# Part of the routing moved into the work before it, in two places of a six-layer MoE and attention kernel

## The chip, the cores and the metric

The kernel runs on one core of a Trainium2 chip. What counts is the device time of one execution in microseconds (us); the time before is a median of three runs.

## The reference

A residual stream `x` of 16 x 256 = 4096 tokens with 128 features goes through six layers, each behind a layer norm without weights:

- top-1 MoE: `h = relu(x W_fc[e])^2`, output `h W_proj[e]`, for the one of 8 experts (hidden size 512) with the largest logit; added with factor 0.5
- attention with 8 heads of 128 dimensions over latent keys and values, causal, in batches of 256 tokens
- top-1 MoE again, with the same weights
- top-4 MoE: softmax over 32 experts, the four largest weights renormalised, each expert `silu(x G_e) * (x U_e)` times `D_e` (hidden size 128), and a shared expert of the same form with hidden size 512 for all tokens; added with factor 0.5
- attention with 16 heads of 8 dimensions, rotary embedding, 4 key heads, no mask
- top-4 MoE again, with the same weights

Routing is discrete, so logits are computed from halves of each number (`product3`: three 16-bit matmuls for one product of 32 bits).

## The kernel before

All 4096 tokens stay on the chip as 32 tiles of 128 tokens (`X`, one tile is 128 partitions by 128 columns). The tiles form eight groups of four (`NG`, `GT`), and two halves (called part 0 and part 1, `q` in the code) of 16 tiles. Five engines run programs of their own, written out by hand in each engine's order, and meet at semaphores: TensorE (PE), VectorE (DVE), ScalarE (ACT), GpSimd (POOL) and SyncE (SP). A `Signal` counts what has been done; `Chain` (L360) makes one DVE instruction wait for the one before it. `each_phase` (L2045) runs the list of layers `moe0, attn0, moe0, moe1, attn1, moe1`, numbered 0 to 5.

**Normalising.** `statistics` (L372) takes a tile's mean and variance, `ln_scales` (L383) turns these into a mean and a factor for many tiles at once (a chain of some 20 short DVE instructions), `ln_center` (L406) writes the four normalised tiles of a group into `XN`, `ln_transpose` (L414) turns them on PE, `ln_half` (ACT, L423) and `ln_rest` (DVE, L429) store the upper and the lower halves of the result in `XT`, and `ln_logits` (L435) multiplies these with the router's weights into a PSUM bank. `ln_vector`, `ln_scalar` and `ln_tensor` (L445 to L475) do all eight groups in a row.

**Routing.** `route_part` (L500), for 16 tiles: the largest values and their indices of each token, one-hot masks of the chosen experts, two matmuls over these (positions inside each expert and totals, `route_tensor`, L477), the slots' row numbers `ROW` (L581), the table of each block's expert `BTAB` (L584), and for the top-4 layer the weights of the four experts. It is almost all one DVE chain of some 90 instructions; the routing buffers lie in a shared scratch area. `route_vector` (L491) runs part 0, then part 1.

**Sending out.** `dispatch_pool` (L627) issues one indirect DMA on POOL for each tile and choice (L636), 64 for one half of the top-4 layer; it writes the tile's rows from `XN` to the slots of their experts in memory. `keep_step` (L620) paces it in pieces ("chunks") of eight DMAs: in the first half a chunk above 3 waits for the shared expert's hidden tiles, `sh_h(4 (chunk - 3))`; in the second half a chunk above 2 waits for the hidden tiles of the experts, `bl_h(3 (chunk - 2))`. SP's `blocks_sync` (L765) loads the slots block by block once the whole first half is sent.

**The top-4 layer.** PE starts the shared expert's first half (`shared_tensor`, L653: 16 hidden tiles of 9 matmuls each, with sums and transposes) when both parts' `BTAB` are there. Then the experts' blocks follow (matmuls at L904, L929, L943, DVE at L1018 to L1032, ACT at L977 to L996), 24 steps for each half, and then the shared expert's second half. At the end POOL gathers the results (L1127) and DVE adds them.

**The top-1 layer's end.** `combine_vector`, `combine_tensor` and `combine_scalar` (L1206, L1268, L1260) add the gathered results two groups at a time and at once normalise and score these groups for the next layer.

**The second attention (`attn1`).** It works on one tile in each "turn"; a turn has stages of several tiles at once (tile `c + 5` is rotated, tile `c + 4` packed by POOL, tile `c + 2` scored and its row maxima taken by four DVE reduces L1987, tile `c` exponentiated on ACT, tile `c - 1` multiplied with values, tile `c - 3` added to `X` at L1997 and its statistics taken). `tile_turns` (L1719) writes the first eight and the last eight turns out and runs 24 in a loop of eight. Its end is followed by the whole normalising and routing of phase 5.

## Time and profile before

| | |
|---|---|
| median of 3 runs | 2070.59 us (2065.9 to 2072.24) |
| profiled execution | 2072.99 us, span 2071.2 us |
| mean granted TensorE clock | 0.786 of full speed |
| busy: PE, DVE, POOL, ACT | 60%, 53%, 39%, 33% of the span |
| DMA | 150.14 MB, mean 72 GB/s |
| indirect DMAs out (L636) | 320, 324.9 us busy |
| indirect DMAs back (L1127) | 320, 304.7 us busy |

The span is from the first to the last instruction of the profiled execution; the device time is a little longer. No engine is busy for the whole time: the layers have different limits, and an average over them says little. In the views below `L636` is line 636 of the kernel, `out<-in` are the tiles an instruction writes and reads, and `[9.71 <-DVE BTAB L584]` behind an instruction says that its engine was idle for 9.71 us before it and what ended this.

### The profile page before, as it was taken

To read this page: it belongs to the slowest core of one execution; us is meant where nothing else is said; L and a number is where in the kernel's file an instruction comes from. 1 tells how busy PE (TensorE), PEld (TensorE's weight loads), DVE (VectorE), ACT (ScalarE), POOL (GpSimd) and SP (SyncE) were. 2 spreads that over 40 slices of the span, in tenths; PEclk is the share of its full clock that TensorE was granted. 3 is DMA by queue.
4 is the path that set the end of the run, shared out by engine and by line. 5 is a ranking of instruction groups with operands and counts; after the bars stand their busy time and mean duration, and the time that the engine had idled before them with its cause. 6 is when DMAs were issued, how large, how long until landed. Compare 5 with 4: busy or idle time off the path is not lost.

```text
span 2071.2 us, 32854 instructions
## 1 busy us (share of the span) xinstructions
PE 1240.3 (60%) x10937; PEld 877.5 (42%) x10969; DVE 1091.3 (53%) x2771; ACT 676.4 (33%) x1039; POOL 798.4 (39%) x989
## 2 busy tenths in 40 slices
PE   2297488862971355675643448888851637846644
PEld 1297456641960124565531214444430226745511
DVE  6545567773468612343553657877668213425414
ACT  2243356740530112332320126666610113413201
POOL 0723235525131764424346322221105654152373
PEclk9998789965985676896876758999855868878876
DMA  6432134401220112343321000000001124433321
GB/s 234 144 88 82 30 128 165 137 2 56 81 59 9 48 65 93 122 130 105 119 65 45 23 11 2 1 0 0 1 1 35 45 94 126 138 96 118 103 58 43
DMA packets 100381, 150.14 MB, mean 72 GB/s; under 512 B 21553, under 2 KB 54961, under 8 KB 99249
## 3 DMA queue, kind: packets, MB, share of 16 engines
q1 hardware_dynamic: 59056, 75.30, 11.6%
q0 software_dynamic: 20480, 41.98, 6.8%
q10 hardware_dynamic: 20736, 31.47, 4.4%
q8 instruction: 62, 1.02, 0.2%
q14 instruction: 47, 0.38, 0.1%
HBM read 74.16 MB, written 74.45 MB: 72 GB/s over the span
## 4 chain that ended last, share of the span: by engine, by line
PE 36%; DVE 19%; another core or an unknown queue 18%; issue 16%; ACT 5%; SPq 3%; DMA 2%; ACTq 1%; DVEq 0%; POOL 0%; POOLq 0%
PE PS L301 4%; PE PS L303 4%; PE PS L943 4%; PE PS L302 4%; PE PS L856 3%; PE PS L929 2%; PE PS L1815 2%; DVE AREA L1987 2%; PE PS L904 2%; SPq L1372 2%; PE PS L1802 1%; PE PS L1790 1%; DVE XN L410 1%; DVE STAT L374 1%
## 5 line engine op out<-in xcount | busy, mean ns | idle before, releaser
L636 POOL DMA_INDIRECT slots_top<-XN,ROW x320 | 324.9, 1015 | 430.8 <-DVE ROW L581 230.8
L1127 POOL DMA_INDIRECT AREA<-results_top,ROW x320 | 304.7, 952 | 469.5 <-DMA results_top<-AREA 240.3
L943 PE MATMUL PS<-WD,AREA 128*128 x768 | 116.0, 299 | 118.9 <-DVE AREA L1018 109.2
L1987 DVE TENSOR_REDUCE AREA<-PS 128x4 f32<-128x1024 f32 x128 | 156.8, 1225 | 40.2 <-PE PS L1790 38.1
L1907 ACT ACTIVATE AREA<-PS,AREA 128x1024 f32<-128x1024 f32 x128 | 142.9, 1117 | 91.3 <-PE PS L1802 89.1
L943 PEld LDWEIGHTS PS<-WD,AREA 128*128 128x128 f32 x768 | 104.5, 211 | 128.9 <-DVE AREA L1018 99.9
L1032 DVE SCALAR_TENSOR_TENSOR AREA<-PS,AREA 128x512 f32<-128x512 f32 x96 | 66.3, 691 | 140.7 <-ACT AREA L996 105.5
L751 DVE SCALAR_TENSOR_TENSOR AREA<-PS,AREA 128x512 f32<-128x512 f32 x64 | 43.9, 691 | 178.7 <-ACT AREA L721 93.9
L301 PE MATMUL PS<-WGU,AREA 128*128 x384 | 116.4, 303 | 30.7 <-issue 15.4
L1018 DVE COPY AREA<-PS 128x512 f32<-128x512 f32 x96 | 66.3, 690 | 121.3 <-remote 87.5
L1021 DVE TENSOR_TENSOR AREA<-PS,AREA 128x512 f16<-128x512 f32 x96 | 66.0, 690 | 119.9 <-ACT AREA L985 62.0
L420 PE MATMUL PS<-IDF,XN 128*128 128x128 f32 x192 | 49.4, 414 | 129.9 <-DVE XN L410 105.1
L1405 POOL TENSOR_TENSOR AREA<-AREA 128x1536 f16<-128x1536 f32 x32 | 92.9, 2905 | 84.8 <-ACT AREA L1620 84.8
L985 ACT ACTIVATE AREA<-PS 128x512 f16<-128x512 f32 x96 | 57.1, 597 | 201.9 <-remote 131.4
L303 PE MATMUL PS<-WGU,AREA 128*128 x384 | 115.2, 300 | 7.4 <-issue 7.2
L302 PE MATMUL PS<-WGU,AREA 128*128 x384 | 116.0, 302 | 3.4 <-issue 3.4
L929 PE MATMUL PS<-IDF,AREA 128*128 128x128 f32 x384 | 69.1, 310 | 68.5 <-DVE AREA L1021 49.9
L856 PE MATMUL PS<-PJ,AREA 128*128 x768 | 102.2, 288 | 10.6 <-DVE AREA L1095 8.4
L996 ACT ACTIVATE AREA<-PS 128x512 f32<-128x512 f32 x96 | 57.3, 597 | 153.4 <-remote 91.4
L721 ACT ACTIVATE AREA<-PS 128x512 f32<-128x512 f32 x64 | 38.1, 598 | 207.0 <-remote 105.2
L1095 DVE SCALAR_TENSOR_TENSOR AREA<-PS,AREA 128x1024 f32<-128x1024 f32 x48 | 58.8, 1224 | 78.7 <-ACT AREA L1067 62.1
L856 PEld LDWEIGHTS PS<-PJ,AREA 128*128 128x128 f32 x768 | 94.1, 199 | 13.1 <-DVE AREA L1095 10.2
(264 smaller groups left out, 3329.1 us busy)
## 6 DMA issues: line engine op xcount, KB each, us to landing
AREA<-slots_top SPq DMA_DIRECT2D x96, 256.0 KB
results_top<-AREA ACTq DMA_DIRECT2D x96, 256.0 KB
slots_top<-ZERO SPq DMA_DIRECT2D x24, 512.0 KB, 3.4
AREA<-slots_top SPq DMA_DIRECT2D x48, 128.0 KB
results_top<-AREA ACTq DMA_DIRECT2D x48, 128.0 KB
AREA<-query_rows SPq DMA_DIRECT2D x48, 128.0 KB, 2.8
slots_top<-XN,ROW POOLq DMA_INDIRECT x320
AREA<-results_top,ROW POOLq DMA_INDIRECT x320
```

The lines of the kernel that those rows point to most:

```text
L301: nc.tensor.matmul(psum, lhs[0], rhs[0], start=start, stop=False, **kw)
L302: nc.tensor.matmul(psum, lhs[0], rhs[1], start=False, stop=False, **kw)
L303: return nc.tensor.matmul(psum, lhs[1], rhs[0], start=False, stop=stop, **kw)
L636: nc.gpsimd.indirect_dma_start(out=L.xs[q], out_offset=bass.IndirectOffsetOnAxis(ap=ROW[:, n:n + 1], axis=0), in_=XN[:, t * D:(t + 1) * D] ...
L856: ins = nc.tensor.matmul(banks(6 + v)[:, j * D:(j + 1) * D], HF[:, v, hc:hc + P], w, start=c == 0, stop=c == L.HC - 1)
L929: ins = nc.tensor.transpose(banks(u % 2)[:, j * P:(j + 1) * P], HF[:, u % 2, j * P:(j + 1) * P], IDF[:, :])
L943: ins = nc.tensor.matmul(banks(6 + v)[:, j * D:(j + 1) * D], HF[:, v, 4 * P + j * P:4 * P + (j + 1) * P], w, start=True, stop=True)
L1018: nc.vector.tensor_copy(HF[:, v, 4 * P:8 * P], banks(v)).then_inc(bl_hc.sem, 1)
L1127: nc.gpsimd.indirect_dma_start(out=slots[L.tag][u][:, c * D:(c + 1) * D], out_offset=None, in_=L.ys[g * GT // L.tiles], in_offset=bass.Ind ...
L1405: nc.gpsimd.tensor_tensor(PB0[1][:, u % 2, :], PF[:, u % 2, :], PB0[0][:, u % 2, :], ALU.subtract).then_inc(a_plo.sem, 1)
L1907: nc.scalar.activation(PF1[c % 2][:, g, :], banks(4, 2), ACT.Exp, bias=LNSP[:, 0:1], scale=SCALE1).then_inc(b_exp.sem, 1)
L1987: nc.vector.reduce_max(by_group(MX[:, c % 2, :], g), PS[:, 2:4, :].rearrange("p b (r k) -> p b r k", k=256), axis=AX.X).then_inc(b_max.sem, 1)
```

## The change

Two edits share the new pieces.

In the second attention, while the tiles are worked on, DVE does in short steps what phase 5 would do first: the scales, the centering and the lower halves for groups 0 to 3, and the whole routing of part 0, up to four steps behind each of the four reduces of a turn (`between`), from turn 15 on. PE gets the transposes in turns 17 to 20, the logits in turn 21, the totals and the positions in turns 23 and 24, all in PSUM bank 7, which the attention's value transposes use too; `route_ahead_read` makes PE wait until DVE has read the bank. ACT gets four upper halves and two exponentials. The top-4 routing has buffers of its own (in the space of the top-1 layer's down weights `PJ`), and each layer its own `ROW`. The turns are no longer a loop. POOL sends all 64 DMAs of the first half right behind its last pack, without `keep_step`. After the attention only groups 4 to 7 are normalised, part 0 needs only its block table, and part 1 is routed.

In the end of the top-1 layer ahead of a top-4 layer (phase 2), part 0 is routed as soon as groups 0 to 3 are scored, ahead of the work on groups 4 to 7. `keep_step` now holds chunks above 4 of the first half, on `sh_h(4 (chunk - 4))`.

The functions that normalise and route became generators, so that they can be run in steps. The core of the diff:

```diff
-        ROW = sb("ROW", [P, NT * 4], I32)
+        ROWS = {L.tag: sb("ROW" + L.tag, [P, NT * L.K], I32) for L in (L0, L1)}
...
         def keep_step(pool, q, chunk):
 
-            if q == 0 and chunk > 3:
-                pool.wait_ge(*sh_h.at(SC * (chunk - 3)))
+            if q == 0 and chunk > 4:
+                pool.wait_ge(*sh_h.at(SC * (chunk - 4)))
             if q == 1 and chunk > 2:
                 pool.wait_ge(*bl_h.at(3 * (chunk - 2)))
 
-        def dispatch_pool(pool, L):
+        def dispatch_pool(pool, L, sent_ahead):
...
-                if L is L1 and n % 8 == 0:
+                if L is L1 and n % 8 == 0 and (q == 1 or not sent_ahead):
                     keep_step(pool, q, n // 8 % 8)
...
+                    if nxt == "moe1" and g + 2 == NG // 2:
+                        dve.wait_ge(*bl_dn.at(L0.steps))
+                        ahead(L0, 1)
+                        route_vector(dve, L1, [0])
+                        ahead(L0, -1)
...
+                if nxt == "moe1" and g + 2 == NG // 2:
+                    pe.wait_ge(*bl_y.at(L0.steps))
+                    ahead(L0, 1)
+                    route_tensor(pe, L1, [0])
+                    ahead(L0, -1)
...
         def tile_turns(eng, turn):
 
-            for c in range(-5, 3):
+            for c in range(-5, NT + 3):
                 turn(0, c)
-            with eng.Fori(0, (NT - 8) // 8) as i:
-                for c in range(3, 11):
-                    turn(i, c)
-            for c in range(NT - 5, NT + 3):
-                turn(0, c)
+
+        SLOT_STEPS = (4, 4, 4, 4)
+        TURNED = {17: 0, 18: 1, 19: 2, 20: 3}
+        SCORED, TOTALS, POSITIONS, STEPS_TO_TOTALS = 21, 23, 24, 8
+
+        def route_ahead(dve, ln_link):
+
+            rt_link = Chain(dve, rt_step)
+            yield 15
+            dve.wait_ge(*ln_stat.at(12))
+            yield from ln_scales(ln_link, 0, 12)
+            for g in range(3):
+                yield from centered(dve, g)
+            yield 18
+            ln_rest(dve, 0, 7, 1)
+            yield 19
+            ln_rest(dve, 1, 7, 1)
+            yield
+            dve.wait_ge(*ln_stat.at(16))
+            yield from ln_scales(ln_link, 12, 16)
+            yield 20
+            ln_rest(dve, 2, 7, 1)
+            yield
+            yield from centered(dve, 3)
+            yield 21
+            ln_rest(dve, 3, 7, 1)
+            yield 22
+            dve.wait_ge(*bias_loaded.at(16))
+            dve.wait_ge(*logits.at(NG // 2))
+            yield from route_part(dve, L1, 0, rt_link, banks(7), (TOTALS + 1, POSITIONS + 1))
+
+        def route_ahead_tensor(pe, c):
+
+            if c in TURNED:
+                pe.wait_ge(*b_on.at(c - 1))
+                ln_transpose(pe, TURNED[c], 7, 1)
+            if c == SCORED:
+                pe.wait_ge(*b_on.at(c - 1))
+                for g in range(NG // 2):
+                    ln_logits(pe, L1, g, 7)
...
+        def route_ahead_read(pe, c):
+
+            if c in TURNED:
+                pe.wait_ge(*ln_xt.at(TURNED[c] + 1))
+            if c == SCORED:
+                pe.wait_ge(*rt_step.at(1))
+            if c == TOTALS:
+                pe.wait_ge(*rt_step.at(STEPS_TO_TOTALS))
+            if c == POSITIONS:
+                pe.wait_ge(*rt_read.at(1))
...
+        def first_group(n):
+
+            return NG // 2 if n > 0 and phases[n - 1] == "attn1" else 0
```

## Rows read from the trace of the kernel before

**Rows 1.** Page, part 3 (a DMA queue) and part 4 (chain by engine)

```profile
q8 instruction: 62, 1.02, 0.2%
...
PE 36%; DVE 19%; another core or an unknown queue 18%; issue 16%; ACT 5%; SPq 3%; DMA 2%; ACTq 1%; DVEq 0%; POOL 0%; POOLq 0%
```

**Rows 2.** Windows, 1469 to 1652 us: length, busy (x count), clock, DMA share, GB/s

```profile
1469.40:1518.20 48.80, 40.17 (x377) 19.08 (x369) 21.80 (x47) 25.54 (x34) 0.00 (x0) 0.78 0.00 1
1518.20:1538.20 20.00, 11.16 (x116) 9.03 (x116) 16.86 (x60) 4.78 (x8) 0.00 (x0) 0.50 0.01 2
1568.30:1596.90 28.60, 1.41 (x3) 0.22 (x4) 25.83 (x91) 0.78 (x2) 22.51 (x21) 0.50 0.14 48
1596.90:1623.70 26.80, 17.77 (x56) 6.46 (x56) 5.98 (x13) 4.91 (x8) 17.90 (x19) 0.75 0.14 48
1623.70:1652.00 28.30, 25.45 (x88) 11.61 (x88) 8.89 (x13) 7.89 (x14) 18.49 (x20) 0.90 0.12 42
```

**Rows 3.** Windows over runs of indirect DMAs (POOL's count), and one behind them

```profile
609.40:628.60 19.20, 5.53 (x63) 4.16 (x64) 12.96 (x49) 2.07 (x4) 14.90 (x15) 0.50 0.18 48
672.90:726.40 53.50, 18.08 (x59) 6.53 (x59) 33.15 (x109) 5.64 (x9) 41.62 (x40) 0.66 0.14 48
743.70:794.20 50.50, 20.12 (x76) 10.99 (x74) 6.20 (x9) 4.67 (x8) 38.40 (x40) 0.68 0.25 82
808.40:818.20 9.80, 5.70 (x50) 4.92 (x47) 2.95 (x5) 2.39 (x4) 7.66 (x8) 0.93 0.37 128
1637.80:1688.10 50.30, 20.34 (x80) 10.73 (x77) 5.91 (x9) 4.67 (x8) 38.39 (x40) 0.72 0.25 82
1702.35:1712.50 10.15, 7.38 (x58) 6.49 (x57) 3.31 (x5) 2.40 (x5) 7.68 (x8) 0.93 0.48 149
1965.30:2025.10 59.80, 23.05 (x70) 9.52 (x71) 11.64 (x28) 4.86 (x9) 45.47 (x48) 0.71 0.24 65
```

**Rows 4.** Timeline, ACT, behind two of POOL's runs

```profile
729.71 0.60 ACT L721 ACTIVATE AREA<-PS 128x512 f32<-128x512 f32 x1 [10.68 <-remote]
...
1694.14 0.60 ACT L996 ACTIVATE AREA<-PS 128x512 f32<-128x512 f32 x1 [24.59 <-remote]
```

**Rows 5.** Timeline, DVE: start, duration, instruction

```profile
617.24 0.69 DVE L432 TENSOR_TENSOR XT<-PS,XT 128x512 f16<-128x512 f32 x1 [0.74 <-issue]
...
644.39 0.68 DVE L512 SCALAR_TENSOR_TENSOR AREA<-PS,BIAS 128x512 f32<-128x512 f32 x1
...
671.83 0.23 DVE L581 TENSOR_TENSOR ROW<-DSI 128x64 int32<-128x64 int32 x1
...
702.56 0.23 DVE L581 TENSOR_TENSOR ROW<-DSI 128x64 int32<-128x64 int32 x1
...
1518.29 0.21 DVE L386 TENSOR_TENSOR TMPS<-STAT 128x32 f32<-128x32 f32 x1
...
1522.21 2.14 DVE L410 TENSOR_SCALAR XN<-X,MEAN,RSTD 128x128 f32<-128x128 f32 x8
1525.29 0.69 DVE L432 TENSOR_TENSOR XT<-PS,XT 128x512 f16<-128x512 f32 x1 [0.94 <-ACT XT L426]
```

**Rows 6.** Groups by line, DVE, 1300 to 1450 us (17 turns)

```profile
L1987 DVE TENSOR_REDUCE AREA<-PS 128x4 f32<-128x1024 f32 x69 | 84.5, 1225 | 16.8 <-PE PS L1790 15.3
...
L1997 DVE SCALAR_TENSOR_TENSOR X<-PS,X 128x128 f32 x17 | 5.0, 292 | 12.7 <-PE PS L1884 12.7
```

**Rows 7.** Timeline, POOL

```profile
672.89 1.00 POOL L636 DMA_INDIRECT slots_top<-XN,ROW  x1 [44.32 <-DVE ROW L581]
...
1468.93 0.43 POOL L1769 TENSOR_TENSOR AREA<-AREA 128x128 f16<-128x128 f32 x1
...
1702.35 0.96 POOL L636 DMA_INDIRECT slots_top<-XN,ROW  x1 [14.20 <-DVE AREA L1032]
```

**Rows 8.** Timeline, PE, the shared expert's start in phase 3

```profile
703.09 0.58 PE L301 MATMUL PS<-XT,SG 128*128 128x512 f16 x1 [9.71 <-DVE BTAB L584]
```

More of the change, by code:

```diff
@@ L532, in route_part @@
                                               IF[:, tq, k].unsqueeze(1).to_broadcast([P, E, TQ]), ALU.is_equal)
-            link(ins)
+                if k < K - 1:
+                    yield
+            yield from link(ins)
             if K == 1:
@@ L541, in route_part @@
-            pos, tot = banks(4)[:, :ET], banks(6)[:, :ET]
+            if beside:
+                yield beside[0]
+                dve.wait_ge(*rt_tot.at(q + 1))
+                tot = LG[:, :ET]
+                yield from link(nc.vector.tensor_copy(tot, banks(7)[:, :ET]))
+                pos = banks(7)[:, :ET]
+            else:
+                dve.wait_ge(*rt_pos.at(q + 1))
+                pos, tot = banks(4)[:, :ET], banks(6)[:, :ET]
             one = ONES[:, 0:1]
-            link(nc.vector.tensor_tensor_scan(CUM[:, :ET], one.to_broadcast([P, ET]), tot, 0.0,
+            yield from link(nc.vector.tensor_tensor_scan(CUM[:, :ET], one.to_broadcast([P, ET]), tot, 0.0,
@@ L552, in route_part @@
-            link(nc.vector.tensor_scalar(NBE[:, :E], NBE[:, :E], -ROUND, None, ALU.add))
-            link(nc.vector.tensor_tensor_scan(BEND[:, :E], one.to_broadcast([P, E]), NBE[:, :E], 0.0,
+            yield from link(nc.vector.tensor_copy(CNT[:, 1:E + 1], et(CUM)[:, :, TQ - 1]))
+            yield from link(nc.vector.tensor_tensor(SLOT[:, :ET], CUM[:, :ET], tot, ALU.subtract))
+            yield from link(nc.vector.tensor_tensor(NBE[:, :E], CNT[:, 1:E + 1], CNT[:, 0:E], ALU.subtract))
+            yield from link(nc.vector.tensor_scalar(NBE[:, :E], NBE[:, :E], 1.0 / P, 0.5 - 0.5 / P, ALU.mult, ALU.add))
@@ L554, in route_part @@
+            yield from link(nc.vector.tensor_scalar(NBE[:, :E], NBE[:, :E], ROUND, None, ALU.add))
+            yield from link(nc.vector.tensor_scalar(NBE[:, :E], NBE[:, :E], -ROUND, None, ALU.add))
+            yield from link(nc.vector.tensor_tensor_scan(BEND[:, :E], one.to_broadcast([P, E]), NBE[:, :E], 0.0,
                                               ALU.mult, ALU.add))
-            link(nc.vector.tensor_tensor(ADJ[:, :E], BEND[:, :E], NBE[:, :E], ALU.subtract))
-            link(nc.vector.scalar_tensor_tensor(out=ADJ[:, :E], in0=ADJ[:, :E], scalar=float(P), in1=CNT[:, 0:E],
+            yield from link(nc.vector.tensor_tensor(ADJ[:, :E], BEND[:, :E], NBE[:, :E], ALU.subtract))
@@ L562, in route_part @@
             nc.vector.tensor_scalar(BEX[:, :], BEX[:, :], float(E - 1), float(L.HC * P), ALU.min, ALU.mult
                                     ).then_inc(rt_bex.sem, 1)
-            link(nc.vector.tensor_tensor(SLOT[:, :ET], SLOT[:, :ET], pos, ALU.add))
-            link(nc.vector.tensor_tensor(et(SLOT), et(SLOT), ADJ[:, :E].unsqueeze(2).to_broadcast([P, E, TQ]),
+            if beside:
+                yield beside[1]
+                dve.wait_ge(*rt_pos.at(q + 1))
+                nc.vector.tensor_tensor(SLOT[:, :ET], SLOT[:, :ET], pos, ALU.add).then_inc(rt_read.sem, 1)
+                dve.wait_ge(*rt_read.at(q + 1))
+            else:
+                yield from link(nc.vector.tensor_tensor(SLOT[:, :ET], SLOT[:, :ET], pos, ALU.add))
@@ L566, in route_part @@
+            yield from link(nc.vector.tensor_tensor(et(SLOT), et(SLOT), ADJ[:, :E].unsqueeze(2).to_broadcast([P, E, TQ]),
                                          ALU.add))
@@ L1944, in attn1_scalar, with attn1_vector, between @@
             tile_turns(act, turn)
-        def attn1_vector(dve, last):
+        def attn1_vector(dve, last, k, ln_link):
+            ln_base(k)
+            ahead_steps, due = route_ahead(dve, ln_link), [NT]
+            due[0] = next(ahead_steps)
+            def between(c, n):
+                for _ in range(n):
+                    if due[0] > c:
+                        return
+                    due[0] = max(due[0], next(ahead_steps, NT + 9) or 0)
             dve.wait_ge(*b_whi.at(1))
```

268 lines of the change are left out of this document (166 added, 102 removed).

## The prediction

> **What bounds the kernel now.** I read the page first, and in it the chain that ended last [rows 1]: TensorE (PE) holds 36% of it and VectorE (DVE) 19%, but 34% is filed under "another core or an unknown queue" and "issue", time in which nothing that the profile shows was waited for. So idle time must be read stretch by stretch. I then cut the end of the second attention and the opening of the MoE after it into windows [rows 2]. The reader is to see three stages there. Until 1518.2 PE is the bound (40.2 of 48.8 us busy). From 1518.2 to 1596.9 only DVE works: PE has 116 matmuls in the first 20 us and 3 in the last 28.6. That stretch of 78.7 us is what the change attacks. From 1596.9 the shared expert runs: 56 matmuls in 26.8 us while GpSimd (POOL) sends out rows, then 88 in 28.3 us.
>
> The third view is POOL's and the engines' timelines. Around a long unbroken run of indirect DMAs PE gets little done, whatever the length of the run: 76 matmuls in 50.5 us, 80 in 50.3 us, 70 in 59.8 us [rows 3]. The engine that waits on PE is then let go some us after the run's last issue: of two runs of 40 that end at 726.4 and 1688.1 [rows 3], ACT starts 3.3 and 6.0 us behind, after 10.7 and 24.6 us of idle that ends with "remote" [rows 4]. The DMA engines are busy for 0.14 to 0.25 of these stretches, so they are not full. DVE's own chain, in contrast, was 25.8 of 28.6 us busy inside a run [rows 2]. That is the fact on which my forecast turns, because the change makes one run of 64 DMAs and puts it over the end of the attention, where PE is the bound.
>
> **Part 1: work put into the attention.** Two sets of scales at 3.9 us each (1518.29 to 1522.21), 16 centerings at 2.14/8, four rests at 0.69 plus up to 0.94 of wait, and part 0 of the routing, about 30 (the two ROWs of the top-4 routing before stand 671.8 and 702.6, 30.7 apart, some 1 of it waiting for PE) [rows 5]: 7.8 + 4.3 + 6.5 + 30 = 48.6 us of DVE. DVE's slack there is 16.8 + 12.7 us over 17 turns [rows 6], 1.74 a turn, and the steps fill twelve turns (15 to 26): 20.9 at most. Some steps are longer than one turn's slack, so I take 17, and the attention grows by 31 us (28 if all slack serves, 49 if none does). PE's added work is some 66 matmuls, under half of the 11.2 us of [rows 2], ACT's four copies and two exponentials; both lie beside DVE. The PE waits that guard the shared bank stand ahead of the value transposes of a turn; behind them on PE queue the scores for the next reduce, which DVE waits for. What they wait for is DVE's own step of the turn before, so by then it is done, and I add nothing; a step that runs late costs at most the 1.6 us of a rest (0.69 + 0.94), for eight such waits 13, and that is inside the bound that no slack serves. Unrolling the turns I cost at nothing: a turn takes 8.8 us in the loop (150 us for 17 [rows 6]), the loop comes round every eight turns, three times in all, and no engine stands there longer than a turn's slack of 1.74; so the bound is 5 us either way.
>
> **Part 2: the dispatch over the attention's end.** POOL's last pack ends 1469.4 [rows 7]; with part 1, 1500.4. There the 64 DMAs start; one takes (50.3 - 1.0)/39 = 1.265 us [rows 3], so 81 us, to 1581.4, without a wait of their own. What is left of the attention from that pack is 377 matmuls in 48.8 us [rows 2]. If PE passes what it does in the longest run (70 in 59.8 us, 1.17 per us), it does 95 of them in the run; released 3.3 us after it, at 1584.7, it needs (377 - 95)/377 x 48.8 = 36.5 more: the attention ends 1621.2 instead of 1518.2. No row has the attention under such a run, so the price is bounded: from nothing (PE keeps its pace, 1549.2) to all of it (48.8 from 1584.7, 1633.5). I take the value by the long runs, since this is the longest one.
>
> **Part 3: what is saved behind it.** Of the 78.7 us go part 0 (30) and half of the groups' normalising (8 of the 16 us from 1522.2 to 1538.2), and 0.3 for the block table comes: 41.0. The shared expert starts at 1662.2 (before: 1596.9). Part 1 of the routing then lets POOL send: 24 DMAs of the second half are free, 30.4 us, in which PE does the 56 matmuls that it did before under 19 DMAs [rows 2], and release is 3.3 later, 1695.9; the other 88 take 28.3 [rows 2], 1724.2. The first three steps of the experts (72 matmuls in the trace up to POOL's wait) go at 58 in 10.15 us [rows 3]: 12.6, 1736.8. In the kernel before, POOL's wait on the third step ends at 1702.35 [rows 7], and behind it nothing differs. This block costs **+34.4 us**.
>
> **Part 4: the same in the top-1 layer's end.** Part 0 of the routing moves ahead of the last four groups: it starts when the rest of group 3 is done, 617.24 + 0.69, and its ROW comes 27.7 later (644.39 to 672.06) [rows 5], 645.6. POOL's first DMA was 0.8 behind ROW at 672.89 [rows 7]; now 646.4, and 40 free ones end at 697.0. DVE does the same work in another order, so the shared expert starts at 703.1 as before [rows 8], now with no run over it. Its steps take nine matmuls each, 2.9 us (28.3/88 x 9), so hidden tile 4 comes at 712.8 (30 matmuls, 24 of its own and six ahead for the next, at 0.32), 8 and 12 at 724.4 and 736.0. Behind the last, POOL has 8 + 24 DMAs, 40.5 us: 776.5. Before, this run ended at 794.2 [rows 3]. **-17.7 us**. It needs the last groups' 64 matmuls (transposes and logits) to pass inside the 50 us run; the nearest row has 63 in 19.2 us under 15 DMAs [rows 3]. Moving keep_step's threshold by one chunk is in these numbers; alone it is worth nothing.
>
> **The sum.** The profiled execution took 2072.99 us, span 2071.2, which is 2.4 above the median of the runs. 2072.99 + 34.4 - 17.7 = 2089.7, and 2.4 less: **2087.3 us**.
>
> **The Trainium skill on this.** The page "DMA: Bandwidth & Descriptors", section "Queues, rings and completion order", says that a DMA engine takes turns between its queue rows packet by packet. By that rule POOL's queue could not hold back another's transfers for long, and this trace agrees so far as its engines are idle for over 0.75 of each run; it does not say why PE stops. If nothing but DMA traffic could link the two engines, the time would be that of rival 1.
>
> In the long runs PE passes 59 to 80 matmuls, whatever their length [rows 3]: a number, rather than a pace. The page "Runtime: NRT & Kernel Launch", section "Instruction fetch mechanics", says that an engine's code is streamed in by a DMA queue of its own, in blocks of 16 KiB, mostly hidden. By that, a run that held this queue would stop PE after a number of instructions: 75 instead of 95 matmuls pass, (377 - 75)/377 x 48.8 = 39.1 are left, and the sum is 2.6 higher. The 62 fetch packets of queue 8 take 0.2% of the DMA engines [rows 1], so no row here shows a fetch that costs time, and my sum leaves it out.
>
> **Rivals.**
> *Rival 1 (the faster side): the run does not hold back the attention.* PE's few matmuls in the runs may be owed to what else was late there: in all of them PE waits on DVE, ACT or a load at some step, and the run may only lie beside it. Then the attention ends 1549.2, the shared expert starts 1590.2, and 33.7 + 28.3 + 12.6 put POOL's third wait at 1664.8: -37.5. With -17.7: 2070.6 - 55.2 = **2015.4**. For it: DVE chains pass unharmed [rows 2], and 63 matmuls passed in 19.2 us under 15 DMAs [rows 3], against 116 in 20 us with no run [rows 2]. Against it: ACT's two idles that end just behind a run [rows 4].
>
> *Rival 2: PE keeps the pace that it has in the short runs,* 50 matmuls in 9.8 us under 8 DMAs [rows 3]. The attention's 377 then take 73.9, to 1574.3; shared 1615.3; third wait 1689.9: -12.5. With -17.7: **2040.4**. Against it: the pace of the longer runs is a quarter of that.
>
> *Rival 3 (slower still): the first block's run holds the last groups' logits.* As forecast, but in part 4 the 64 matmuls do not pass in the 50 us; they come 3.3 behind 697.0, and part 1's ROW 27.7 later at 728.0. The shared expert starts 24.9 later, the run ends 801.4 instead of 794.2: +7.2. It decides as soon as PE passes fewer than 64 matmuls; the long runs passed 70 to 80, one of 40 only 59 [rows 3]. 34.4 + 7.2: **2112.2**.
>
> **How the numbers follow.** Forecast 0.36: the rows with 40 to 48 DMAs all point to it. Rival 1 0.24, rival 2 0.16, rival 3 0.24. About 0.3% (6 us) is what a measurement of this kernel can tell from no change. The forecast's own range, by the bounds of part 1 (28 to 49) and of part 2 (all of the 48.8 left over), is 2084 to 2118, and if the run passes twice the matmuls it ends 12 us lower, so 0.08 of it lies within 6 us of before. Faster 0.40 (rivals 1 and 2), same 0.08, slower 0.52. As both signs hold much of the chance, the range goes from rival 1 to rival 3 with a few us more, into which the forecast's upper bound falls: 2013 to 2117. Outside is no more than the far halves of rivals 1 and 3.
>
> **What would show it.** Right: an unbroken row of 64 DMAs from about 1500 over the attention's end; in it a window with some 95 matmuls where before 377 took 48.8 us; an attention end some 3 us or more behind the last issue; long idles of ACT or DVE that end with "remote" or "issue". Turns 15 to 26 at 11 to 12 us instead of 9 show part 1. A first DMA of the block at 646 and the run before the experts ending near 776 show part 4. Wrong: if the attention's matmuls in the run go on at 7 per us (rival 1), or if the run before the experts ends behind 794 (rival 3); or if turns 15 to 26 keep their length, in which case every figure of the last block falls by up to 31 us.

## The result, and the profile after

The changed kernel takes 2135.06 us (median of 10 runs, 2130.51 to 2142.55), the kernel before 2067.02 us in as many runs. The ratio is 1.0329, 95% interval 1.0306 to 1.0351: 3.3% slower, 68 us. I had forecast slower by 17 us, with a range that ended at 2117. The sign was right, the size and the range were not.

The profiled execution of the changed kernel has a span of 2142.1 us. The chain that ended last has the same engines as before [rows 1], but 4 points more of it lie under an unknown queue:

```profile
PE 35%; another core or an unknown queue 22%; DVE 21%; issue 13%; ACT 5%; SPq 2%; DMA 2%; ACTq 0%; DVEq 0%; POOL 0%; POOLq 0%
```

The windows of the changed kernel over the two places of the change (columns as in [rows 2]) answer to [rows 2, 3]:

```profile
662.30:718.60 56.30, 5.37 (x40) 3.65 (x40) 19.14 (x83) 1.21 (x3) 38.45 (x40) 0.50 0.14 47
...
1533.30:1614.10 80.80, 12.21 (x107) 5.22 (x105) 7.00 (x11) 5.99 (x8) 61.56 (x64) 0.55 0.15 51
1614.10:1658.30 44.20, 26.50 (x263) 12.59 (x263) 14.60 (x36) 19.65 (x26) 0.02 (x1) 0.77 0.01 3
1658.30:1703.60 45.30, 9.26 (x73) 5.51 (x73) 37.63 (x137) 3.16 (x6) 3.13 (x4) 0.50 0.03 8
```

The second line is the run of 64 DMAs over the attention's end: PE gets 107 matmuls in 80.8 us, where 377 took 48.8 before. The first is the run of 40 in the top-1 layer's end, with 40 matmuls in 56 us. POOL's timeline gives the dates (against 672.89, 1468.93 and 1702.35 in [rows 7]; 808.40 in [rows 3]):

```profile
662.27 1.00 POOL L705 DMA_INDIRECT slots_top<-XN,ROWtop  x1 [31.58 <-DVE ROWtop L649]
...
842.31 0.96 POOL L705 DMA_INDIRECT slots_top<-XN,ROWtop  x1 [15.44 <-DVE AREA L1101]
...
1532.60 0.43 POOL L1913 TENSOR_TENSOR AREA<-AREA 128x128 f16<-128x128 f32 x1
1533.35 1.04 POOL L705 DMA_INDIRECT slots_top<-XN,ROWtop  x1 [0.32 <-issue]
...
1771.56 0.96 POOL L705 DMA_INDIRECT slots_top<-XN,ROWtop  x1 [41.94 <-DVE AREA L1101]
```

POOL's first wait on the experts' third step ends at 842.3 in phase 3, where it was 808.4: 34 us of the 68 are lost by there, where I had forecast a gain of 18. (Some 3 of the 34 are older: POOL's last sixteen gathers in the top-1 layer's end begin at 609.8 in this trace and at 607.0 in that of before.) In phase 5 it ends at 1771.6 against 1702.35, so 35 us more are lost there, where I had forecast 34.

**Where phase 3 lost its time.** The timeline of DVE, ACT and PE in the changed kernel:

```profile
633.70 0.69 DVE L560 SCALAR_TENSOR_TENSOR PJ<-PS,BIAS 128x512 f32<-128x512 f32 x1 [11.59 <-remote]
...
718.58 0.60 ACT L458 ACTIVATE XT<-PS 128x512 f16<-128x512 f32 x1 [43.97 <-remote]
...
748.61 0.23 DVE L649 TENSOR_TENSOR ROWtop<-DSI 128x64 int32<-128x64 int32 x1
...
751.41 0.58 PE L311 MATMUL PS<-XT,SG 128*128 128x512 f16 x1 [11.97 <-DVE BTAB L543]
```

Here "remote" means that the profile finds no instruction that ended the wait. The routing's first step stood 11.6 us, until 3 us behind the end (630.7) of the gathers that POOL was still issuing. The upper half of group 6 then stood 44 us, until 6 us behind the end (712.6) of the run of 40. So part 1 was routed 46 us later than before, and the shared expert started at 751.4 instead of 703.1 [rows 8].

**What is late is PE's increment, not PE.** An engine tells another that a step is done by raising a semaphore (an increment). The same view inside the run over the attention:

```profile
1540.54 0.39 PE L1935 MATMUL PS<-AREA 32*128 32x256 f16 x4 [1.15 <-DVE AREA L2147]
1558.24 0.61 PE L1935 MATMUL PS<-AREA 32*128 32x256 f16 x4 [5.82 <-DVE AREA L2147]
...
1556.87 1.23 DVE L2147 TENSOR_REDUCE AREA<-PS 128x4 f32<-128x1024 f32 x1 [16.13 <-remote]
...
1590.50 1.23 DVE L2147 TENSOR_REDUCE AREA<-PS 128x4 f32<-128x1024 f32 x1 [24.80 <-remote]
1622.00 0.29 DVE L2158 SCALAR_TENSOR_TENSOR X<-PS,X 128x128 f32<-128x128 f32 x1 [30.28 <-remote]
...
1623.43 1.12 ACT L2056 ACTIVATE AREA<-PS,AREA 128x1024 f32<-128x1024 f32 x1 [43.02 <-remote]
```

PE has multiplied the scores by 1540.9, and DVE, which waits for them, reduces them at 1556.9; the next scores are done at 1558.9 and reduced at 1590.5. PE itself starts 0.1 us behind what it waits for (1558.24, where the reduce of 1556.87 has ended at 1558.10). The trace's semaphore records say the same. End of the matmul that carries an increment, and when the increment was seen:

```
L1947  ends 1539.39  seen 1550.53      L1985  ends 1541.27  seen 1565.25
L1935  ends 1540.93  seen 1556.85      L2013  ends 1541.38  seen 1568.05
L1947  ends 1552.42  seen 1579.28      L1935  ends 1558.85  seen 1590.48
L2032  ends 1569.20  seen 1621.98      L1947  ends 1581.17  seen 1623.41
```

Until the run starts, at 1533.35, the lag is 0.01 to 0.05 us. Inside the run it grows to 60 (L1973, ended 1560.91, seen 1620.58), the increments arrive in the order of their matmuls, and the last ones come together from 1620 to 1624, 6 to 10 us behind the end of the run (1614.1). The same records, where the trace has all of them, tell it of other runs: over the attention's end the lag is at most 0.02 us in `b_held` of part 2, which has no DMA there, and at most 0.43 us in `b_landed_each` of part 4, which has one every 2.5 us.

### The profile page after: what moved, and what is told of

Same layout as the page of the kernel before. It is cut to its first block, busy times and chain, and to the rows that moved or that the text cites. A ratio compares the mean times of both kernels' runs of the same rounds, so it can differ in the third digit from the quotient of the medians.

```text
span 2142.1 us, 32278 instructions
## 1 busy us (share of the span) xinstructions
PE 1238.3 (58%) x10937; PEld 874.7 (41%) x10969; DVE 1092.9 (51%) x2810; ACT 675.7 (32%) x1039; POOL 793.2 (37%) x989
## 3 DMA queue, kind: packets, MB, share of 16 engines
q1 hardware_dynamic: 59056, 75.30, 11.2%
## 4 chain that ended last, share of the span: by engine, by line
PE 35%; another core or an unknown queue 22%; DVE 21%; issue 13%; ACT 5%; SPq 2%; DMA 2%; ACTq 0%; DVEq 0%; POOL 0%; POOLq 0%
PE PS L311 4%; PE PS L313 4%; PE PS L1012 4%; PE PS L312 4%; PE PS L925 3%; DVE AREA L2147 2%; PE PS L998 2%; PE PS L973 2%; PE PS L1960 2%; DVE XN L431 1%; SPq L1453 1%; PE PS L1947 1%; PE PS L1935 1%; PE PS L738 1%
## 5 line engine op out<-in xcount | busy, mean ns | idle before, releaser
L705 POOL DMA_INDIRECT slots_top<-XN,ROWtop x320 | 320.1, 1000 | 475.7 <-DVE ROWtop L649 206.2
L1196 POOL DMA_INDIRECT AREA<-results_top,ROWtop x320 | 304.0, 950 | 471.8 <-DMA results_top<-AREA 245.9
L311 PE MATMUL PS<-WGU,AREA 128*128 x384 | 114.9, 299 | 23.8 <-DVE AREA L1090 17.5
L312 PE MATMUL PS<-WGU,AREA 128*128 x384 | 114.4, 298 | 8.0 <-issue 7.9
L313 PE MATMUL PS<-WGU,AREA 128*128 x384 | 114.0, 297 | 8.3 <-issue 8.3
L684 POOL TENSOR_TENSOR SPARE<-HALFNEG 1x1 f32<-1x1 f32 x64 | 11.8, 184 | 231.2 <-DVE AREA L2124 231.2
```

Of the source, the lines that this page charges most:

```text
L311: nc.tensor.matmul(psum, lhs[0], rhs[0], start=start, stop=False, **kw)
L312: nc.tensor.matmul(psum, lhs[0], rhs[1], start=False, stop=False, **kw)
L313: return nc.tensor.matmul(psum, lhs[1], rhs[0], start=False, stop=stop, **kw)
L705: nc.gpsimd.indirect_dma_start(out=L.xs[q], out_offset=bass.IndirectOffsetOnAxis(ap=ROWS[L.tag][:, n:n + 1], axis=0), in_=XN[:, t * D:(t + ...
L1196: nc.gpsimd.indirect_dma_start(out=slots[L.tag][u][:, c * D:(c + 1) * D], out_offset=None, in_=L.ys[g * GT // L.tiles], in_offset=bass.Ind ...
```

## The experiments

A ratio is the time of a run's kernel over that of the kernel before on the same chip, with its 95% interval in brackets. The chips differ (medians of before 2044 to 2073), so I compare ratios across chips and not times. Stages are compared by the length of the attention, from the first to the last tile added to `X`: 258.2 us before, 365.5 in the changed kernel.

**1. The two halves alone.** `b_only` takes out the three blocks in the top-1 layer's end and restores the threshold; `a_only` keeps these and takes the routing out of the attention, whose turns stay unrolled.

```diff
# b_only, at three places, and the threshold back to 3
-                    if nxt == "moe1" and g + 2 == NG // 2:
+                    if False:
# a_only, with the calls of route_ahead's parts taken out of the turns
-            return NG // 2 if n > 0 and phases[n - 1] == "attn1" else 0
+            return 0
```

> Only the half of the change in the second attention; the top-1 layer's end and the chunk threshold are as before. Theory (POOL's run of indirect DMAs delays PE's semaphore increments wherever it lies): the two halves of the change add up; in the changed kernel's trace the last block slipped by 69.3 - 32.7 = 36.6 us, so 2067 + 36 = 2103 us. Rival (the time went into the unrolled turns and longer code, everywhere from there on): the attention's turns 0 to 14 are longer than the 8.8 us of before, and the sum comes near the changed kernel's, 2135.

> Only the half in the top-1 layer's end, with the threshold of four chunks and the unrolled turns, without any routing in the attention. Theory: the last 64 matmuls' increments are held until some 6 us behind the run of 40, part 1 comes 27 us later, and the attention starts 32.7 later as in the changed kernel: 2067 + 33 = 2100 us. My prediction's part 4 had 2067 - 18 = 2049. Rival (the loss comes of the unrolled turns): the first turn of the attention starts within 5 us of before's, 1259.

`b_only`: 1.0196 (1.0141 to 1.0252), +40 us. `a_only`: 1.0191 (1.0132 to 1.0251), +39 us. Together they are 79, and not the 68 of the whole. Some 12 us of `a_only`'s 39 are not lost in the top-1 layer's end: there is no dispatch over its attention, so the moved threshold of `keep_step` acts in phase 5 too, and POOL sends 48 DMAs without a pause instead of 40. From its first DMA there (1582.56) to the end of its wait on the third step are 148.1 us, where before had 135.7 (1566.68 to 1702.35); the line is

```profile
1730.66 0.96 POOL L705 DMA_INDIRECT slots_top<-XN,ROWtop  x1 [24.36 <-DVE AREA L1101]
```

In phase 3 `a_only` took 29 us longer than before from the first of these gathers (594.8) to the third step (825.4). In `b_only` nothing is displaced by the other half, so it can be read against my dates directly:

```profile
1500.80:1581.40 80.60, 12.24 (x107) 5.17 (x104) 6.92 (x11) 5.98 (x8) 61.35 (x64) 0.55 0.15 52
1581.40:1628.50 47.10, 30.12 (x263) 13.70 (x263) 14.51 (x36) 19.71 (x26) 0.00 (x0) 0.68 0.01 3
```

I had the run from 1500.4 to 1581.4 with 95 matmuls and the end of the attention at 1621. In `a_only`, with its turns unrolled, the first tile is added at 1273 and the last at 1533: 260 us against 258.2. Unrolling costs nothing that counts, and that rival falls. ACT stood in `a_only` as in the changed kernel, until 6.0 us behind the end of the run of 40 (697.6):

```profile
703.66 1.08 ACT L458 ACTIVATE XT<-PS 128x512 f16<-128x512 f32 x2 [43.96 <-remote]
```

**2. The routing in the attention, without the run over it.**

```diff
+                if n == 0 and sent_ahead:
+                    pool.wait_ge(*logits.at(NG))
-                if L is L1 and n % 8 == 0 and (q == 1 or not sent_ahead):
+                if L is L1 and n % 8 == 0:
```

> b_only, but POOL sends nothing of the first half until the logits of group 7 are there, and keep_step is as before. Theory: the attention ends 31 us later (1549) and no longer 107; the part of 45.4 us behind it (as in the changed kernel) puts the shared expert's start at 1595, before 1597, and POOL starts at 1562 against 1567: 2067 - 2 to -5, 2063 us. Rival (the routing's steps in the attention cost PE more than DVE's 31): shared start behind 1600, over 2070.

0.9957 (0.9906 to 1.0008): 9 us less by the ratio, with an interval that just reaches no change. The attention takes 288.5 us, 30 more than before; that is DVE's routing, forecast as 31. These 30 us are not spread over the twelve turns as I had it: five turns near the end take 11.2 to 15.2 us each, some 20 us more than in before. The other 81 us of `b_only`'s 369.6 are the run's.

**3. The run in bunches of four.**

```diff
+                if sent_ahead and n % 4 == 0 and n < 32:
+                    pool.wait_ge(b_oadd.sem, 25 + n // 4)
+                if sent_ahead and n == 32:
+                    pool.wait_ge(*logits.at(NG))
```

> b_only, but POOL sends four DMAs behind each of the last eight tiles of the attention (32 in all) and the other 32 when group 7's logits are there, without keep_step. Theory (increments are late only in a run and catch up behind it): bunches of 5 us cost the attention at most 10 us; then the shared expert starts at 1595 to 1605 and has under it a run of 6 + 24 DMAs: POOL's third wait ends at 1677 to 1687 instead of 1702: 2067 - 25 to -15, 2047 us. Rival (each DMA costs the attention the same whether bunched or not, 76 us for 64): 32 of them cost 38, the third wait ends at 1715, 2080.

0.9967 (0.9914 to 1.002), 7 us less where 20 were forecast. The attention takes 295.3 us: bunches of four (26 of the 32 DMAs start before its end) cost it 7 us, where 64 in a run cost 81. The rest met the second half's DMAs in one run of 56 over the shared expert, and POOL's wait on the third step ended 44.6 us behind it. That is at 1686.1, inside the forecast of 1677 to 1687 and 16 us before the kernel before's; why the whole gained only 7 is not shown:

```profile
1686.09 0.96 POOL L709 DMA_INDIRECT slots_top<-XN,ROWtop  x1 [44.58 <-DVE AREA L1105]
```

`b_bunched` puts the second half's DMAs in bunches too (behind every third hidden tile, then every one and a half steps).

```diff
+                if sent_ahead and q == 1 and n % 4 == 0:
+                    k = (n - 64) // 4
+                    if k < 5:
+                        pool.wait_ge(*sh_h.at(2 + 3 * k))
+                    else:
+                        pool.wait_ge(*bl_h.at(1 + 3 * (k - 5) // 2))
```

> b_four_per_turn, and the second half's DMAs go in bunches of four too: five bunches on every third hidden tile of the shared expert, eleven on every one and a half steps of the experts. b_four_per_turn lost its gain to the run of 56 over the shared expert. Theory (a bunch of four costs PE 1 us, a run costs its length): shared start at 1600, its end at 1655, the third step at 1668 instead of 1702, 2067 - 34 = 2033 us. Rival (bunches behind hidden tiles are as dear as a run): third step at 1686 or later, 2060.

0.9814 (0.9758 to 0.9869): 38 us less, near the 34 forecast, though a run of 40 (1543.9 to 1597.6) still stood in its trace. The same idea in the kernel before, as `before_bunched` (24 free, then four behind every one and a half hidden tiles):

```diff
+                if L is L1 and n % 4 == 0:
+                    k = n // 4 % 16
+                    if q == 0 and k > 5:
+                        pool.wait_ge(*sh_h.at(1 + 3 * (k - 6) // 2))
+                    if q == 1:
+                        pool.wait_ge(*bl_h.at(1 + 5 * k // 4))
```

> The kernel before with keep_step alone changed, in both top-4 layers: 24 free DMAs, then bunches of four behind every one and a half hidden tiles of the shared expert, and the second half in bunches of four behind every one and a quarter steps of the experts. Theory: the 40 DMAs over the shared expert cost it 10 to 15 us instead of some 46 for all of its 64, the third step comes 20 to 30 us earlier in each layer, 2067 - 50 = 2017 us (2000 to 2045). Rival (the cost is by DMA, not by run): 2067.

0.9868 (0.9813 to 0.9923), 27 us of the 50 forecast. Right behind the 24 free DMAs its timeline has another 24 without a pause (701.5 to 731.5): when the waits of several bunches are already met, pacing by hidden tiles makes no gap.

**4. What breaks the hold.** Three variants of `b_only`'s run of 64: with a wait for each DMA's landing; with 64 of the 128 rows in each DMA (the others are left out); with two fills of a scratch tile between DMAs and no wait for a DMA.

```diff
+                if sent_ahead and n < 64:
+                    pool.wait_ge(*dp_sent[q].at(16 * (n + 1)))
...
+                p = P // 2 if sent_ahead and n < 64 else P
...
+                if sent_ahead and q == 0:
+                    for half in range(2):
+                        nc.gpsimd.memset(GAP[:, :], 0.0).then_inc(gap_done.sem, 1)
+                        pool.wait_ge(gap_done.sem, 2 * n + half + 1)
```

> b_only, but in the run of 64 over the attention's end POOL waits for each DMA to land before it issues the next. Theory A (PE's increments are held up only while indirect DMAs follow each other without a gap): the attention ends at about 1545 to 1560 instead of 1628, the DMAs take over 3 us each, the experts wait for them, and the time is over 2110. Theory B (each indirect DMA costs PE's increments the same, spaced or not): the attention still ends 76 us late or later, beyond 1600.

> b_only, but the 64 DMAs of that run send the first 64 of the 128 rows of a tile only; the other rows of the first half are left out of the last layer. If the hold goes by rows (descriptors), an issue takes 0.6 to 0.8 us, the run some 45 and the attention ends near 1592 (36 us earlier than in b_only); if it goes by instruction, the run stays 81 us and the attention ends at 1628.

> b_only, but between any two DMAs of the run of 64 POOL fills a small scratch tile twice (about 1.2 us) and waits for nothing that the DMAs do. In b_landed_each the attention's end was not late at all (282 us from the first tile's end to the last against 288 in b_held). Theory G (what frees PE's increments is the gap between issues): the attention takes 280 to 290 us here too. Theory L (what frees them is that the DMA has landed before the next, few in flight): it takes over 330 us.

The windows from the first DMA to the attention's end, or the run's, in `b_landed_each`, `b_busy_gap` and `b_half_rows`:

```profile
1472.60:1516.30 43.70, 34.52 (x369) 16.42 (x366) 21.14 (x47) 25.44 (x34) 16.37 (x17) 0.91 0.08 26
```

```profile
1494.90:1537.30 42.40, 32.80 (x369) 16.16 (x367) 21.56 (x47) 25.36 (x34) 35.61 (x63) 0.95 0.10 32
```

```profile
1486.60:1563.90 77.30, 9.75 (x86) 4.45 (x84) 5.66 (x10) 4.87 (x7) 58.06 (x64) 0.55 0.11 27
```

With a gap PE does the attention's 369 matmuls in 42 to 44 us beside POOL's DMAs, where the kernel before took 48.8 us for 377 without any. The granted clock was 0.91 and 0.95 here against 0.78 there, so a small cost of the DMAs may hide behind the faster clock. Only 17 and 21 of the 64 DMAs start before the attention ends. It needs no landing, only the gap: the timeline of POOL in `b_busy_gap` shows a DMA every 2.04 us,

```profile
1511.34 0.97 POOL L707 DMA_INDIRECT slots_top<-XN,ROWtop  x1 [0.28 <-POOL GAP L712]
1512.31 0.80 POOL L712 MEMSET GAP<- 128x320 f16 x2
1513.39 0.96 POOL L707 DMA_INDIRECT slots_top<-XN,ROWtop  x1 [0.28 <-POOL GAP L712]
```

and in `b_landed_each` one every 2.5. With half the rows an issue still takes 0.9 us and the hold is the same (attention 368.4 us): it goes by instruction, not by row. Each of the three was run once, so their times say little: 2042.14 us for `b_landed_each` and 2086.79 for `b_half_rows` (before: 2045.65), 2039.62 for `b_busy_gap` (before: 2068.24). What I read from them is the attention, which is 87 us or more longer with half the rows than with a gap. `b_landed_each` was forecast at over 2110, with more than 3 us a DMA; at 2.5 the last one was issued by 1634.3, and the wait on the third step ended at 1671.3, so the experts did not come later.

**5. A gap in every dispatch.** The changed kernel whole, keep_step out, and

```diff
+                if L is L1 and n % 4 == 3:
+                    pool.wait_ge(*dp_sent[q].at(16 * (n % 64 + 1)))
```

(`n % 2 == 1` in `after_landed2`); `after_landed4_gathers` also extends to all groups the wait that the top-1 layer's gathers had for groups 0 to 3:

```diff
-                    if L is L0 and c == 3 and g < NG // 2:
+                    if L is L0 and c == 3:
```

> The changed kernel with both halves, keep_step taken out; in the top-4 layers POOL waits behind every fourth DMA until it has landed. Theory (a gap of a landing after four DMAs lets PE's increments through): four DMAs take 6.3 us, 64 take 101; in phase 3 the first half is sent from 662 to 763, the experts' third step ends at 776 instead of 808; in phase 5 at 1660 instead of 1702 beside the attention's own: 70 us less than before in all, 1997 against 2067 (1980 to 2015). Rival (a bunch of four with 1.3 us of gap still holds, as only single ones were shown harmless): no better than before, over 2060.

> The same with the wait behind every second DMA: 64 take 121 us, so the first half of phase 3 is there at 783 and the third step at 796; phase 5 has the time for it behind the attention. Theory: 10 to 20 us more than after_landed4, still 50 less than before, 2015. Rival (see after_landed4): this one is faster than after_landed4.

> after_landed4, and in the top-1 layers' end the gathers of groups 4 to 7 wait for each group of four to land, as those of groups 0 to 3 did. In the changed kernel the first routing step waited 11.6 us for group 3's logits under these gathers. Theory: the routing starts 8 to 11 us earlier, so does the dispatch; 5 to 10 us less than after_landed4. Rival: the gathers' own end comes 4 us later and takes it back: the same as after_landed4.

0.9453 (0.9388 to 0.9517), 0.9746 (0.9684 to 0.9808) and 0.9351 (0.9292 to 0.9410). All three beat both kernels. The first gained 113 us where 70 were forecast. DVE's instruction for the experts' third step ended at 776.2 in phase 3, as forecast; in phase 5 it ended at 1607.5 where 1660 was forecast, so the rest of the gain arose between them, and no run separates what gave it. The gathers' wait gave 23 us instead of 5 to 10. `after_landed2` is 58 us slower than `after_landed4`, not 10 to 20: at 1.9 us a DMA, POOL sends its last of phase 3 at 909.5, and at 867.1 with four. DVE's first routing step is no longer held:

```profile
608.30 0.69 DVE L560 SCALAR_TENSOR_TENSOR PJ<-PS,BIAS 128x512 f32<-128x512 f32 x1 [1.26 <-PE PS L313]
```

**6. What the change is worth then.** The same pacing on the kernel before, and on each half:

> The kernel before, without the change, with the pacing of after_landed4_gathers alone (no keep_step, a landing behind every four DMAs of the top-4 dispatch, and of every group's gathers in the top-1 layer's end). Theory (the change is good in itself and was eaten by the hold): this gains only part: the first half is sent 101 us behind its ROW, at 774 and 1668, the third steps come at 788 and 1682 instead of 808 and 1702; with 5 of the gathers 45 us less than before, 2023 against 2068. Rival (the pacing is all, and moving the routing is worth nothing): the same as after_landed4_gathers, 1932.

> The same pacing with the half of the change in the top-1 layer's end alone. Theory: the first half is sent 26 us earlier or more in phase 3 and phase 5 is as in before_landed4_gathers: 25 to 40 us less than that, 1990. Rival of part 4 (the early routing only moves the wait): equal to before_landed4_gathers.

> The same pacing with the half of the change in the second attention alone. Theory: what after_landed4_gathers has beside a_landed4_gathers and before_landed4_gathers, so that the two halves add up: 40 to 60 us less than before_landed4_gathers, 1975. Rival (the halves share a gain): the sum of both gains differs from the whole by over 15 us.

0.9650 (0.9594 to 0.9706), 0.9529 (0.9489 to 0.9569) and 0.9482 (0.9441 to 0.9523). So the half in the top-1 layer's end gains 1.2 points (26 us in medians on one chip, forecast 25 to 40), the half in the attention 1.7 (38 us, just under the 40 to 60 forecast), and together they should give 0.936, where 0.935 was measured for both on another chip. The pacing alone gained 70 us, more than the 45 forecast.

**7. The gathers of the top-4 layers' end too, and eight instead of four.**

```diff
+                    if L is L1 and c % 4 == 3 and g < NG - 1:
+                        pool.wait_ge(*got.at(16 * (L.turn[g] * GK + c + 1)))
```

> after_landed4_gathers, and the gathers of the top-4 layers' end wait for each four to land as well (but the last group's). Theory: there PE normalises the next layer's groups or the shared expert's second half under runs of 24 and 48 gathers, so some 10 us go in each of the two layers: 1912. Rival (POOL itself is the bound there, and 128 gathers with 32 gaps take 32 x 1.3 = 42 us longer): slower than after_landed4_gathers by 20 us or more.

> The kernel before, without the change, with all of after_all_landed4's pacing (top-4 dispatch, top-4 gathers but the last group's, top-1 gathers). Theory (the change is worth what it was at the last pacing, 0.965 to 0.935, some 60 us): ratio to before 0.915 to 0.925. Rival (POOL is now the bound from its first DMA of each top-4 layer on, 209 us for 128 of them, and the change moves that start by 26 us in phase 3 and by some 67 behind the attention): the change is worth more, ratio 0.93.

> after_all_landed4 with the wait for a landing behind every eighth DMA of the top-4 layers instead of every fourth (the top-1 gathers stay at four). POOL is busy without a break for 209 us in each of four stretches of after_all_landed4, 1.63 us for a DMA; at eight it is 1.45, 186 us. Theory (a gap after eight lets the increments through nearly as well): up to 60 us less than after_all_landed4, ratio 0.86 to 0.88. Rival (the hold grows with the length of a bunch and eight is too long): more than after_all_landed4, over 0.90.

`after_all_landed4`: 0.8885 (0.8847 to 0.8922), 1815.43 us against 2044.3. `before_all_landed4`: 0.9126 (0.9075 to 0.9176). `after_all_landed8`: 0.9635 (0.9588 to 0.9681). The gathers' gaps were worth five points, where I had expected one. The change is worth 2.4 points under this pacing; the 3.0 of part 6 is not clearly more, as each difference is known to some 0.6 to 0.9 points, and nothing shows that it became worth more. `after_all_landed8` was forecast at 0.86 to 0.88 and is over 0.90, as its rival said: eight in a bunch is clearly too many. Windows over the attention's end in `after_landed4` (to its end) and `after_all_landed8` (to the end of the 64 DMAs):

```profile
1447.30:1508.50 61.20, 45.65 (x369) 20.71 (x366) 21.14 (x46) 25.89 (x34) 38.23 (x40) 0.65 0.13 43
```

```profile
1444.80:1534.00 89.20, 28.89 (x215) 11.33 (x213) 16.87 (x28) 13.93 (x17) 61.36 (x64) 0.54 0.14 47
```

Set side by side, with the same work in the attention and the first half's 64 DMAs started at the same point of it:

| DMAs without a gap | gap | one DMA every | DMAs that start before the attention's end | attention, us |
|---|---|---|---|---|
| none over it (`b_held`) | | | 0 | 288.5 |
| 1 (`b_busy_gap`, `b_landed_each`) | 1.1, 1.5 us | 2.1, 2.5 us | 21, 17 | 280.0, 281.6 |
| 2 (`after_landed2`) | 1.5 us | 1.9 us | 26 | 287.9 |
| 4 (`after_landed4`) | 1.5 us | 1.6 us | 40 | 299.0 |
| 8 (`after_all_landed8`) | 1.5 us | 1.4 us | 64 | 353.4 |
| 64 (`b_only`) | | 1.26 us | 64 | 369.6 |

The bunch and the mean spacing change together in this table, and no run has evenly spaced DMAs at 1.4 or 1.6 us, so a limit on the mean rate is a rival that it leaves standing. One thing speaks against it: in `after_all_landed8` the lag of PE's increments does not pile up over the eight bunches. It stays at 14 us or less all the way (in the semaphores whose records are complete), where the run of 64 drives it to 60.

In the fastest kernel (`after_all_landed4`) POOL seems to be what the top-4 layers run by. Its four stretches of 128 DMAs have no pause over 4.5 us, two of them sending out and two gathering:

```profile
627.90:838.30 210.40, 128.93 (x883) 93.04 (x883) 109.57 (x274) 56.98 (x99) 124.57 (x128) 0.82 0.31 100
839.90:1049.00 209.10, 134.66 (x844) 95.82 (x844) 124.44 (x354) 56.55 (x99) 121.62 (x128) 0.83 0.34 101
1358.30:1566.30 208.00, 149.72 (x1026) 90.68 (x1024) 105.09 (x252) 68.88 (x109) 125.42 (x128) 0.77 0.25 85
1598.90:1807.90 209.00, 125.84 (x786) 89.21 (x784) 93.36 (x214) 50.71 (x88) 121.34 (x128) 0.83 0.35 102
```

PE gets 3.8 to 4.9 matmuls per us there, with POOL's DMAs all the way, against 1.1 to 1.6 in the long runs of [rows 3].

## Why the prediction was wrong, step by step

- **Part 1, 31 us of routing in the attention: right in size.** `b_held` measured 30. That it lay in five turns, and not evenly in twelve, was not forecast. Unrolling at nothing: right within 2 us (`a_only`).
- **Part 2, the run over the attention: right in size.** The run stood at 1500.8 to 1581.4 in `b_only`, 107 matmuls passed for 95, and the attention ended at 1628 for 1621. Of the 7 us, 5.5 are the release: the attention went on at 1590.2, 8.8 us behind the run and not 3.3. What was left then took 38.3 us for 36.5, although it was 263 matmuls and not 282; the granted clock from 1581.4 on was 0.68 against 0.78 before, which may be the reason.
- **Part 3: right.** The first matmul of the shared expert stood 43.6 us behind the attention's end (1701.9 - 1658.3) for 41.0. The wait on the third step ended at 1742.1 in `b_only`, for 1736.8, and `b_only` cost 40 us for 34.4.
- **Part 4 is the step that failed: -17.7 us forecast, +34 measured** at the third step of phase 3 in the changed kernel (29 in `a_only`). Nearly the whole miss is there, since the second block came out at 35 for 34.4. Two terms were wrong. "Its ROW comes 27.7 later, 645.6" let the routing start at group 3's rest (617.9). It started at 633.7: 4.2 us of that are an earlier stage of this trace being later, and 11.6 are the hold of the logits' increment by gathers that stood in my own row (609.4 to 628.6). And "It needs the last groups' 64 matmuls ... to pass inside the 50 us run": 40 passed, and ACT was let go 6 us behind it. A third statement was wrong too, "alone it is worth nothing" of `keep_step`'s threshold, but the changed kernel doesn't show it: in `a_only` it cost 12 us in phase 5.
- **Rival 3 was the right one.** I gave it 0.24. It named the mechanism but had +7.2: it put the shared expert's start at 728.0, and it was 751.4. Of these 23 us, 16 are the later start, 3 the release (6.0 instead of 3.3), 2.5 the routing of part 1 (30 instead of 27.7), and the rest lies between its ROW and the first matmul (2.8 us instead of 0.5).
- **Why the range failed.** Rival 3 was priced with the shorter of two releases and without any hold by the gathers, and the range was closed 5 us above it. My own rows would have allowed a release at 6.0 (2.7 us more) and a routing held until 3.3 us behind the gathers' end at 628.6 (14 us more): 2129.
- **Behind both: I counted the wrong thing.** I read the rows as a number of matmuls that a run lets pass. What a run delays is each increment that PE sends. A chain that goes to and fro between PE and another engine (transpose, copy, rest, logits) needs few matmuls and many increments, which is why the 64 matmuls of part 4 didn't pass where 80 had in another run. The semaphore records of the kernel before show it: a matmul of L303 ended at 1666.91 inside its run of 40, its increment was seen at 1694.12, and ACT started at 1694.14 [rows 4].
- **Rival 1** (the run doesn't hold the attention) and **rival 2** (the pace of the short runs) are both refuted by `b_only`. Rival 2's rows had 8 DMAs with 6 us of pause behind them; with 1.5 us behind eight the attention took 353 us.
- **The rule of the Trainium skill** that I weighed, "DMA: Bandwidth & Descriptors", section "Queues, rings and completion order", speaks of the DMA engines' turns between queues. It is not refuted. The DMA engines are not where the hold is: their busy share in it is 0.15, and half the bytes held as long. The other, "Runtime: NRT & Kernel Launch", section "Instruction fetch mechanics", on code streaming, is no explanation either: in `b_landed_each` the same instructions went through in 43.7 us.

What the change does is sound: with gaps between the DMAs it gains 3.0 and 2.4 points in the two pairs of parts 6 and 7. As it was made, it moved two unbroken runs of DMAs over work in which PE's increments are on the path, and in place of a gain of 50 to 60 us came a loss of 68.

Left open: which part of the chip carries PE's increments together with what POOL's issues produce, and why a gap of 1.1 us clears it; also whether the gap itself counts or the mean spacing of the DMAs. No run here looks inside.

## What to carry to other kernels

Before moving a burst of indirect DMAs to an earlier place, look at what will run under it: a chain on VectorE alone goes on, if at times more slowly, while one that needs TensorE's semaphore increments can stand until 3 to 10 us after the burst. Break every such burst: a wait for the landing behind every fourth DMA, in the dispatch and in the gathers (6.3 us instead of 5.1 for four), took 11% off this kernel together with the change, and nearly 9% without it. Pacing by the progress of the work took 1.3% (`before_bunched`). Too many gaps cost as well: behind every second DMA it was 58 us slower than behind every fourth. When a wait ends with "remote" just behind another engine's burst, compare the end of the releasing instruction with the semaphore's own record before counting instructions.

## What the runs showed of the hardware that I had not expected

- PE's increments were seen up to 60 us after the matmul that carried them (L1973, 1560.91 to 1620.58) while GpSimd issued indirect DMAs without a gap. DVE's increments to PE were not late in the same stretch (PE at 1558.24 for a reduce that ended 1558.10).
- The hold depends on the instructions and their spacing and not on rows: 64 rows instead of 128 left it as it was (attention 368.4 and 369.6 us), a gap of 1.1 us behind each DMA took it away (280.0 us), gaps of 1.5 us behind every eighth took away 16 of its 81 us (353.4 us).
- DVE's chain on itself was slower for a while in the run of 40 as well: from 681 to 689 us, 19 us behind the run's start, its steps of 0.2 us came every 0.7 to 1.4 us, in the changed kernel's timeline:

```profile
684.19 0.17 DVE L418 TENSOR_TENSOR TMPS<-TMPS,HVAR 128x8 f32<-128x8 f32 x1 [0.53 <-DVE TMPS L417]
684.90 0.17 DVE L419 SCALAR_TENSOR_TENSOR RSTD<-TMPS,RSTD 128x8 f32<-128x8 f32 x1 [0.55 <-DVE TMPS L418]
```

- The Trainium skill's page "SBUF — State Buffer", section "Who interferes with whom", has DVE holding back a DMA issued by GpSimd through a shared port. The direction measured here, a GpSimd DMA holding back another engine, is not that one: the DMAs kept their 1.26 us in the run over the attention (64 in 80.8 us) while PE's increments waited.
